# Attention with row maxima written into the score operand by VectorE, and a third operand stack

### What is the reference?

```
h = layernorm(x)
q, k, v = h @ wq, h @ wk, h @ wv          # 32 heads of 16
q, k = rotary(q), rotary(k)
scores = where(causal, q k^T * 0.25, min)
x = x + (softmax(scores) v) @ wo
h = layernorm(x)
p = softmax(h @ W_router^T); top 2 of 8, renormalised
x = x + h @ W_base^T + b_base + 2 * sum_e p_e (h A_e^T) B_e
```

### What was edited?

- The maxima of a group leave PSUM by one VectorE multiplication (`fill`) with minus the 8 x 8 identity: they become 8 rows of the stack, row i holding the negated maxima of query block i and zeros elsewhere. The stack has 8 rows of ones against them, 104 partitions in place of 97. `negate`, `max_rows` and the two transfers of a group (`rows_in`) go.
- The stacks of the groups are 0, 1, 0, 1, 0, 1, 2, 0; stack 2 lies in the room of `k_high`, which is free once all M steps are done.
- Probabilities of group 2 and of those from 4 on have places of their own (`probs`, `tables_k`, `slots`); before, batches b and b + 2 shared one place in every group.
- From group 5 on the scores take four banks of PSUM in turn, before it two. The maxima take banks 2 and 3, other steps 6 and 7.
- `reduce` of the first 512 keys takes both groups of a pair in one instruction.
- `end_weights` becomes six steps (`end_load 0` to `5`).
- The whole plan has a new order.

```diff
-SROWS = 3 * 2 * HD + 1
+SROWS = 3 * 2 * HD + NB
+STACK = (0, 1, 0, 1, 0, 1, 2, 0)
+LATE = 2
+MORE_BANKS_FROM = 5
...
-    swap K 1 1; M 1 1 0; rows 0; V 6 2; negate 0; reduce 2 0 0; add K 1 1; reduce 3 0 0; rows_in 0; rows 1; reduce 2 1 0; M 1 2 0;
...
-    reduce 5 6 0; S 2 0; end_weights; PV 1 1; high K 3 0; mult K 3 1; exp 1 10; M 2 7 0; low K 3 0; PV 1 2; swap Q 3 0; exp 2 0;
-    S 2 1; rows 3; mask 1 3; exp 2 1; S 2 2; reduce 4 6 1; reduce 5 6 1; exp 2 2; S 2 3; add Q 3 0; PV 1 3; reduce 4 7 0; M 2 7 1;
-    exp 2 3; S 2 4; store K 3 0 0; S 2 5; negate 3; reduce 5 7 0; mask 2 0; exp 2 4; rows_in 3; reduce 4 7 1; high Q 3 0; S 2 6;
-    exp 2 5; swap K 3 1; low Q 3 0; rows 4; store K 3 0 1; S 2 7; negate 4; diag 3 1; exp 2 6; rows_in 4; exp 2 7; S 2 8; add K 3 1;
-    reduce 5 7 1; diag 3 0; S 2 9; merge 1 0 2; store Q 3 0 0; rows 5; M 3 0 0; negate 5; mask 2 1; M 3 1 0; store Q 3 0 1;
-    high K 3 1; PV 2 0; reduce 6 0 0; reduce 7 0 0; rows_in 5; low K 3 1; reduce 6 1 0; exp 2 8; PV 2 1; divide 0 0 2; exp 2 9;
-    store K 3 1 0; S 2 10; M 3 2 0; exp 2 10; mask 2 2; store K 3 1 1; S 3 0; S 3 1; load 4; mask 2 3; PV 2 2; exp 3 0; PV 2 3;
...
+    diag 3 1; store Q 3 0 0; K 3 1 3; S 1 7; mult K 3 1; end_load 0; S 1 8; exp 1 7; M 2 3 0; end_load 1; exp 1 8; mask 1 1; S 1 9;
+    M 2 4 0; swap K 3 1; end_load 2; exp 1 9; rows 2; S 1 10; store Q 3 0 1; mask 1 2; reduce 4 3 0; PV 1 1; add K 3 1; end_load 3;
+    reduce 5 3 0; PV 1 2; end_load 4; exp 1 10; reduce 4 4 0; M 2 4 1; load 3; mask 1 3; high K 3 1; PV 1 3; low K 3 1; fill 2;
+    merge 1 0 2; rows 3; S 2 0; store K 3 1 0; S 2 1; exp 2 0; store K 3 1 1; fill 3; exp 2 1; S 2 2; end_load 5; exp 2 2; S 2 3;
+    divide 0 0 2; exp 2 3; S 2 4; WT 0; S 2 5; mask 2 0; WT 1; PV 2 0; WT_low 0; WT 2; WT 3; WT_low 1; reduce 5 4 0; reduce 4 4 1;
...
-            def load_rows(g):
-
-                s = g % STACKS
-                sp.wait_ge(rows_read, rows_turn[g] + 1)
-                slot_free(sp, g)
-                for pair in range(PAIRS):
...
-                    sp.dma_start(dst.bitcast(F32), src.bitcast(F32)).then_inc(rows_loaded[s], 16)
...
-            def negate(g):
-
-                act.wait_ge(rows_filled, rows_turn[g] + 1)
-                if g >= 2:
-                    act.wait_ge(rows_loaded[(g - 2) % STACKS], 32 * ((g - 2) // STACKS + 1))
-                nc.scalar.activation(max_rows[:, g % 2], ps[0:NB, shared_bank("rows", g), 0:P], ACT.Copy, scale=-1.0).then_inc(rows_read, 1)
...
+            def fill_rows(g):
...
+                dve.wait_ge(rows_filled, rows_turn[g] + 1)
+                slot_free(dve, g)
+                heads = ps[0:NB, shared_bank("rows", g), 0:P].rearrange("p (k n) -> p k n", k=PAIRS)
+                dst = stack_of(g)[SROWS - NB:SROWS, :, S:].rearrange("p k (i n) -> p k i n", i=NB)
+                nc.vector.tensor_tensor(dst, heads.unsqueeze(2).broadcast_to([NB, PAIRS, NB, 2 * OWN]),
+                                        own_block.unsqueeze(1).unsqueeze(3).broadcast_to([NB, PAIRS, NB, 2 * OWN]), ALU.mult).then_inc(rows_read, 1)
...
+                    if g % 2 == 0:
+                        bank = MAX_BANK[k // 2 % 2][0]
+                        dve.wait_ge(max_filled, k + 2)
+                        nc.vector.tensor_reduce(max_parts[:, g:g + 2, i - NB // 2], ps[:, bank:bank + 2], AX.X, ALU.max).then_inc(max_read, 2)
```

More of the change, by code:

```diff
@@ L68, in batch_at @@
     return sum(blocks_of(k) for k in BATCHES[j // 2] if k < j)
+BATCH_BLOCKS = tuple(sum(blocks_of(j) for j in js) for js in BATCHES)
+BATCH_AT = tuple(sum(BATCH_BLOCKS[:b]) for b in range(len(BATCHES) + 1))
+OLD_PLACES = (0, 1, 3)
 def unit_blocks(u):
@@ L80 @@
[L80 to L91, removed]
@@ L96 @@
[L96 to L107, removed]
@@ L120 @@
[L120 to L127, removed]
@@ new lines @@
+    K 1 0 0; W_low Q 2; store K 0 1 1; K 1 0 1; K 1 0 2; W_low Q 3; K 1 0 3; V 2 2; ones; mult K 1 0; V 2 3; swap K 1 0; Q 1 0 0;
+    copy_V 2; Q 1 0 1; Q 1 0 2; M 0 3 0; M 0 4 0; reduce 0 3 0; add K 1 0; V 3 0; load 0; reduce 1 3 0; V 3 1; reduce 0 4 0;
+    high K 1 0; V 3 2; low K 1 0; M 0 4 1; V 3 3; reduce 1 4 0; reduce 0 4 1; store K 1 0 0; reduce 1 4 1; M 0 5 0; copy_V 3;
+    store K 1 0 1; M 0 5 1; reduce 0 5 0; Q 1 0 3; load 1; K 1 1 0; K 1 1 1; reduce 1 5 0; reduce 0 5 1; reduce 1 5 1; K 1 1 2;
@@ new lines @@
+    mult Q 1 0; K 1 1 3; M 0 6 0; mult K 1 1; M 0 6 1; V 4 0; V 4 1; reduce 0 6 0; V 5 0; V 5 1; reduce 1 6 0; swap Q 1 0; M 0 7 0;
+    swap K 1 1; add Q 1 0; V 4 2; reduce 0 6 1; V 4 3; reduce 1 6 1; add K 1 1; high Q 1 0; V 5 2; reduce 0 7 0; diag 1 0;
+    store Q 1 0 0; V 5 3; low Q 1 0; copy_V 4; M 0 7 1; diag 1 1; copy_V 5; V 6 0; reduce 1 7 0; reduce 0 7 1; store Q 1 0 1;
+    high K 1 1; V 6 1; reduce 1 7 1; low K 1 1; store K 1 1 0; rows 0; V 6 2; fill 0; V 6 3; store K 1 1 1; M 1 0 0; copy_V 6;
@@ new lines @@
+    M 1 1 0; reduce 2 0 0; K 2 0 0; reduce 3 0 0; reduce 2 1 0; K 2 0 1; reduce 3 1 0; K 2 0 2; K 2 0 3; M 1 2 0; mult K 2 0; M 1 3 0;
+    V 7 0; reduce 2 2 0; V 7 1; swap K 2 0; V 7 2; reduce 3 2 0; V 7 3; add K 2 0; reduce 2 3 0; rows 1; copy_V 7; S 0 0; M 1 4 0;
+    fill 1; exp 0 0; Q 2 0 0; Q 2 0 1; high K 2 0; Q 2 0 2; reduce 3 3 0; Q 2 0 3; low K 2 0; store K 2 0 0; K 2 1 0; reduce 2 4 0;
+    M 1 4 1; S 0 1; store K 2 0 1; mult Q 2 0; S 0 2; exp 0 1; K 2 1 1; exp 0 2; K 2 1 2; swap Q 2 0; S 0 3; K 2 1 3; exp 0 3;
@@ new lines @@
+    S 0 10; add K 3 0; PV 0 1; load 2; reduce 3 6 0; reduce 2 6 1; S 1 0; exp 0 10; mask 0 2; M 1 7 0; reduce 3 6 1; high K 3 0;
+    mask 0 3; PV 0 2; reduce 2 7 0; low K 3 0; PV 0 3; exp 1 0; S 1 1; store K 3 0 0; M 1 7 1; O 0 0 2; reduce 3 7 0; M 2 0 0; S 1 2;
+    reduce 2 7 1; store K 3 0 1; Q 3 0 0; exp 1 1; Q 3 0 1; reduce 3 7 1; Q 3 0 2; exp 1 2; Q 3 0 3; reduce 4 0 0; S 1 3;
+    reduce 5 0 0; S 1 4; exp 1 3; mult Q 3 0; M 2 1 0; M 2 2 0; exp 1 4; S 1 5; mask 1 0; exp 1 5; S 1 6; PV 1 0; swap Q 3 0; exp 1 6;
@@ new lines @@
+    reduce 5 6 0; reduce 4 6 1; M 2 7 0; exp 2 6; reduce 5 6 1; WT 9; S 2 8; WT_low 5; reduce 4 7 0; M 2 7 1; exp 2 7; exp 2 8; S 2 9;
+    reduce 5 7 0; reduce 4 7 1; M 3 0 0; mask 2 1; exp 2 9; S 2 10; WT_low 6; PV 2 1; reduce 5 7 1; exp 2 10; load 4; reduce 6 0 0;
+    rows 4; WT_low 7; M 3 1 0; reduce 7 0 0; fill 4; M 3 2 0; WT_low 8; rows 5; reduce 6 1 0; reduce 7 1 0; mask 2 2; reduce 6 2 0;
+    M 3 3 0; S 3 0; WT_low 9; reduce 7 2 0; S 3 1; exp 3 0; PV 2 2; reduce 6 3 0; exp 3 1; mask 2 3; S 3 2; reduce 7 3 0; M 3 4 0;
@@ new lines @@
+    exp 3 2; S 3 3; reduce 6 4 0; PV 2 3; exp 3 3; S 3 4; O 2 0 2; M 3 4 1; mask 3 0; reduce 7 4 0; S 3 5; reduce 6 4 1; M 3 5 0;
+    reduce 7 4 1; exp 3 4; PV 3 0; reduce 6 5 0; exp 3 5; S 3 6; S 3 7; reduce 7 5 0; exp 3 6; M 3 5 1; M 3 6 0; exp 3 7;
+    reduce 6 5 1; S 3 8; reduce 7 5 1; mask 3 1; S 3 9; exp 3 8; reduce 6 6 0; M 3 6 1; exp 3 9; PV 3 1; mask 3 2; S 3 10;
+    reduce 7 6 0; reduce 6 6 1; PV 3 2; exp 3 10; load 5; fill 5; M 3 7 0; mask 3 3; PV 3 3; reduce 7 6 1; S 4 0; merge 3 0 2; S 4 1;
@@ new lines @@
+    exp 4 0; M 3 7 1; exp 4 1; late_ones; load 6; S 4 2; divide 1 0 2; exp 4 2; S 4 3; exp 4 3; S 4 4; exp 4 4; S 4 5; mask 4 0;
+    exp 4 5; S 4 6; PV 4 0; exp 4 6; reduce 6 7 0; att_high 1 0 2; S 4 7; S 4 8; att_low 1 0 2; exp 4 7; exp 4 8; reduce 7 7 0;
+    reduce 6 7 1; S 4 9; mask 4 1; exp 4 9; S 4 10; reduce 7 7 1; rows 6; mask 4 2; exp 4 10; load 7; PV 4 1; fill 6; mask 4 3;
+    PV 4 2; PV 4 3; rows 7; O 4 0 2; S 5 0; fill 7; S 5 1; S 5 2; S 5 3; exp 5 0; WO 0 0 2; exp 5 1; exp 5 2; S 5 4; exp 5 3; S 5 5;
@@ L179, in preln_block @@
     rows_turn = {s[0]: k for k, s in enumerate(order("rows"))}
-    assert order("negate") == order("rows")
+    assert order("fill") == order("rows")
     shared = [s for s in plan if s[0] == "rows" or (s[0] == "V" and s[2] == 0) or (s[0] in ("K", "Q") and s[3] == 0)]
@@ L222, in preln_block @@
             stack = own("stack", [P, STACKS, PAIRS, S + 2 * NQ], F32R)
+        with ExitStack() as stage:
+            own("to_k_high_too", [P, 2 * KT * S + 2 * 3 * KT * D])
+            late_stack = own("late_stack", [P, PAIRS, S + 2 * NQ], F32R)
         with ExitStack() as stage:
@@ L272, in preln_block @@
         q_low_parts = nc.dram_tensor("q_low_parts", [KT, P, 2 * NQ], F32).ap()
-        T_BANK, SCORE_BANK, MAX_BANK, WARM_BANK = (0, 1, 4), (0, 1), ((4, 5), (2, 6)), 5
-        O_BANK = [7] * (GROUPS - 1) + [3]
+        T_BANK, MAX_BANK, WARM_BANK = (0, 1, 4), ((4, 5), (2, 3)), 5
+        O_BANK = [7, 7, 7, 7, 7, 7, 7, 6]
         WO_BANK, BASE_BANK = (4, 5), (0, 1)
+        score_banks = [0, 1] * (NU * MORE_BANKS_FROM // 2) + [0] * (NU * MORE_BANKS_FROM % 2)
+        FEW_BANKS = len(score_banks)
+        score_banks += [k % 4 for k in range(FEW_BANKS, NU * GROUPS)]
         def score_bank(g, u):
-            return ps[:, SCORE_BANK[score_turn[g, u] % len(SCORE_BANK)]]
+            return ps[:, score_banks[score_turn[g, u]]]
```

(117 more changed lines are left out.)

95 lines of the change are left out of this document (58 added, 37 removed).

### Where does the old version spend its time?

The page is one execution under the profiler, slowest core; times in us unless marked ns, Lnnn a source line. Parts: engine busy times, 40 slices in busy tenths (PEclk is TensorE's granted clock), DMA queues, the critical chain, the costliest instruction groups (busy, mean ns, idle before and its releaser), DMA issues.

```text
span 226.0 us, 3341 instructions; the slowest of 8 cores (217.9 to 226.0 us)
## 1 busy us (share of the span) xinstructions
PE 181.8 (80%) x1134; PEld 115.5 (51%) x1134; DVE 120.1 (53%) x308; ACT 85.2 (38%) x176; POOL 87.5 (39%) x109
## 2 busy tenths in 40 slices
PE   7768699999999999999982089801999889883693
...
DVE  0379615985875699668883015600850032057673
ACT  2158534201312253262550146600644764761110
...
PEclk9979979999999999999978555875556996999599
DMA  5999721267992228940999112089509137000002
GB/s 137 257 336 275 260 50 46 96 139 175 214 248 72 40 56 181 181 124 0 217 358 285 51 64 78 5 174 215 121 0 183 30 62 152 0 3 0 0 0 93
DMA packets 11648, 28.12 MB, mean 124 GB/s; under 512 B 1648, under 2 KB 1776, under 8 KB 11248
## 3 DMA queue, kind: packets, MB, share of 16 engines
...
q10 hardware_dynamic: 432, 0.60, 1.1%
...
## 4 chain that ended last, share of the span: by engine, by line
PE 64%; DMA 15%; issue 6%; ACT 5%; DVE 4%; SPq 3%; POOL 1%; ACTq 0%; DVEq 0%
PE ps L932 29%; PE ps L1013 13%; PE ps L1039 9%; DMA probs<-wv 8%; PE ps L987 8%; DMA stack<-max_rows 7%; ACT probs L646 5%; PE ps L1051 3%; SPq L398 1%; PE ps L1069 1%; PE ps L1060 1%; DVE small L835 1%; DVE y L913 1%; DVE x L831 1%; POOL w_hl L500 1%
## 5 line engine op out<-in xcount | busy, mean ns | idle before, releaser
L1013 PE MATMUL ps<-stack 97*128 97x512 f32 (+7 forms) x128 | 42.5, 414 | 27.2 <-ACT probs L646 15.4
L646 ACT ACTIVATE probs<-ps 128x384 f32<-128x384 f32 (+3 forms) x88 | 43.2, 518 | 55.5 <-PE ps L1013 35.3
L1013 PEld LDWEIGHTS ps<-stack 97*128 97x128 f32 x128 | 23.4, 220 | 45.8 <-ACT probs L646 28.5
L535 POOL TENSOR_SCALAR_AFFINE_SELECT probs<-probs 128x256 f32<-128x256 f32 x32 | 14.6, 456 | 63.1 <-ACT probs L646 63.1
L932 PE MATMUL ps<-xT,w_hl 128*128 128x512 f32 (+1 forms) x144 | 37.7, 407 | 0.0
L932 PEld LDWEIGHTS ps<-xT,w_hl 128*128 128x128 f32 x144 | 26.9, 194 | 6.1 <-issue 1.8
L932 PE MATMUL ps<-w_hl,xT 128*128 128x512 f32 x96 | 27.8, 424 | 2.0 <-POOL w_hl L500 2.0
L1039 PE MATMUL ps<-probs,v_all 128*32 128x96 f32 (+7 forms) x512 | 25.9, 341 | 0.0
L797 DVE CUSTOM_DVE_ANT_0 junk<-ps,max_mask 128x128 bf16<-128x128 f32 (+3 forms) x32 | 14.2, 486 | 19.2 <-PE ps L987 19.2
L789 DVE TENSOR_REDUCE max_parts<-ps 128x1 f32<-128x512 f32 x32 | 20.7, 683 | 5.2 <-PE ps L987 5.0
L807 DVE SCALAR_TENSOR_TENSOR sums<-ps,cst,sums 128x256 f32<-128x256 f32 (+1 forms) x5 | 2.1, 426 | 37.9 <-PE ps L1039 37.9
(11 more groups left out here) (100 smaller groups left out, 215.4 us busy)
## 6 DMA issues: line engine op xcount, KB each, us to landing
...
```

The source lines that it names most:

```text
L535: nc.gpsimd.affine_select(both, both, [[0, 2], [0, GH], [PER_BATCH, OWN]], ALU.is_ge, 0.0, base=PER_BATCH - 1, channel_multiplier=-1).then ...
L646: nc.scalar.activation(dst, src, ACT.Exp, scale=SCALE).then_inc(exp_done, 1)
L1013: last = mm(bank[:, at:at + cols], stack[0:SROWS, s, pair, j * P:(j + 1) * P], stack[0:SROWS, s, pair, S + 2 * OWN * j:], start=at == 0, s ...
```

### How fast was the old version?

| | before |
|---|---|
| median of 3 runs | 231.65 us (228.09 to 232.99) |
| the profiled execution: time / span of its slowest core | 227.75 / 226.0 us |
| spans of the 8 cores | 217.9 to 226.0 us |
| granted TensorE clock, by core | 0.829 to 0.859 |
| busy: TensorE, VectorE, ScalarE, GpSimd | 181.8, 120.1, 85.2, 87.5 us |
| VectorE: multiplication of 128 x 1024 elements out of PSUM (L752), mean | 1.223 us |
| VectorE: maximum over 128 x 512 elements out of PSUM (L789), mean | 0.683 us |
| share of the chain that ended last: TensorE, DMA | 64%, 15% |

### Did it help?

Change in run time: -11.5%.

| | before | after |
|---|---|---|
| median (runs) | 231.36 us (4) | 203.7 us (4) |
| range | 228.09 to 232.99 | 203.24 to 209.51 |
| ratio, 95% interval | | 0.8855, 0.8608 to 0.9102 |
| profiled execution: span of the slowest core | 226.0 us | 201.6 us |
| spans of the 8 cores | 217.9 to 226.0 us | 192.1 to 201.6 us |

A forecast was written before the change was run, and what follows sets the result against it. The prediction took TensorE to set the time until about 113 us, then two standstills. From 231.65 us it took 20.7 us of waits and 8 us of clock, giving 203 us, range 194 to 215.

The forecast's parts named there:

- The two waits, 20.7 us: After about 113 us, TensorE's waits behind group 3's maxima and group 4's stack load both go, 20.7 us.
- Clock, 8 us gained: Around the two waits, TensorE's busy time at granted 0.60 and 0.50 shortens by 12.8 us at full clock, 8 counted.
- Banks, homes and third stack, "a few us at most": In the last groups these remove waits, a few us at most; the new order may lose as much.
- VectorE's write, 1.22 us each, mostly hidden: Eight writes of about 1.22 us on VectorE, little used after 113 us; two may show before groups 0 and 1.
- The way to no gain: ScalarE waits 15.23 us for an end weight, group 4's load is 10.7 us late, writes cost 5 us: about 236 us.

### Why was the prediction right in its sum and wrong in two of its terms?

The time was forecast as 203 us (194 to 215) and came out as 203.7. The main cause is that two long waits of TensorE went: in the median of the cores its idle time fell from 41.0 to 18.7 us. The second cause is that the scores of the last three groups take four banks of PSUM in turn in place of two, which is worth 10 to 12 us. Between them lies a gain of clock that was forecast at 8 us and for the most part did not come. Clock here is the granted clock of TensorE, a share of 2.4 GHz; 0.50 is 1.2 GHz.

- **The two waits, 20.7 us: right.** One came from the small row transfers issued behind the end weights, which held ScalarE and through it TensorE; the other from a stack load held up in the queue behind a row transfer that was not yet allowed. TensorE's idle time in the work after 104 us fell from 36.4 to 11.5 us on the slowest core. With the negation and the row transfers put back into the new kernel it took 218.48 us, with one wait of 17.8 us on the slowest core (14.3 to 17.9 us on the eight) for the row of maxima. With VectorE's write put alone into the old kernel both long waits went and it took 221.4 us, 10.5 us less.
- **What the queue's order alone would have brought: not part of the forecast.** In the old kernel, with the end weights behind group 3's row and group 4's load ahead of group 5's row, the time was 219.62 us, about 12 us less. The first wait went; group 4 still waited 9.3 us, since its load now met the end weights and the stores.
- **Clock, 8 us gained: the term that was mis-sized.** The forecast took the granted 0.50 and 0.60 around the waits for their consequence and expected the full clock once they were gone. TensorE's busy time on the slowest core is 182.0 us after 181.8, and in the median of the cores 179.3 after 182.5: 3.2 us less, and 1.2 us more (183.7 us on cores 4 to 7) where all of the change but the four banks was in. The premise was right for the old order: with only the two steps of the queue moved, the old kernel's clock from 113 to 129 us rose from between 0.50 and 0.73 to between 0.79 and 0.89, by core, and the median busy time fell by 4.5 us. But with VectorE's write as the only change it rose by 4.8 us, as the clock fell at other times. And the new order has a fall of its own: on its slowest core it runs at 0.50 from about 113 to 160 us, although TensorE works 27.9 of the 28.4 us from 129.0 to 157.4. The fall stands behind a short stop, in which TensorE waits 1.4 us for VectorE's write; with that write moved earlier the stop stayed, as a wait of 1.6 us for a maximum, and the time was 204.09 us. So whether the stop brings the fall is open. In the old kernel, too, the clock fell ahead of the first long wait, came back, and fell again within it, as these windows (stretch, us, busy time of TensorE, its weight loads, VectorE, ScalarE, GpSimd, then granted clock, DMA share, GB/s) show.

```profile
112.00:116.00 4.00, 3.18 (x28) 1.75 (x28) 3.85 (x11) 3.53 (x10) 2.05 (x3) 1.00 1.05 336
116.00:120.00 4.00, 3.82 (x39) 1.88 (x37) 3.35 (x11) 0.26 (x1) 1.60 (x2) 0.58 0.90 306
120.00:124.00 4.00, 0.00 (x0) 0.00 (x0) 0.70 (x3) 0.00 (x0) 0.00 (x0) 0.85 0.96 299
124.00:128.00 4.00, 0.00 (x0) 0.00 (x0) 0.00 (x0) 0.00 (x0) 0.00 (x0) 0.50 0.32 90
```

  TensorE was busy 3.82 of 4 us while it was granted 0.58; the wait begins after that. So the low clock around a wait is not all the wait's doing, and taking the wait away gives back only a part of it, if any.
- **Banks, homes and third stack, "a few us at most": mis-sized.** With two score banks to the end, as the only thing undone, the kernel took 215.44 us, 11.7 us more; with two stacks as well 218.71 us. With two banks the scores of the last two groups take 15.6 us in place of 11.6 on cores at full clock. These 4.0 us are the handover between TensorE and ScalarE, in stops of at most 0.4 us that had looked too small to be priced. The rest is not settled. On the slowest core of that execution these scores take 17.9 us, as its clock falls from 1.00 to 0.59 within them, but that two banks bring this fall is not shown. With two stacks TensorE waits 2.0 to 4.0 us for a stack load. The new homes of the probabilities and the new order were not measured alone.
- **VectorE's write, 1.22 us each, mostly hidden: right in size, wrong in place.** Eight took 1.22 us each. TensorE waited 2.0 us for them in two places, 1.4 us of it for the write of group 2 and none before the scores of group 0 or 1, where the forecast had them.
- **The way to no gain did not come about.** ScalarE has no wait for an end weight on the slowest core, and none over 0.8 us on another, and group 4's load was issued at 125.08 us, long before its use. Its time was also added up wrongly: laid on the forecast, its terms give 203 + 15.2 + 10.7 + 5 = 233.9 us, not 236.

In medians of the cores (of cores 4 to 7 where the banks stayed two) all but the banks brought 41.0 - 22.0 = 19.0 us less idle time and 1.2 us more busy time; the banks 3.3 us less idle and 4.4 us less busy time; together 25.5 us of the 25.8 us between the spans. The forecast had 20.7 us of waits and 8 us of clock. That the sum came out to the microsecond is luck: the missing price of the banks stood in for a gain of clock that did not come with the waits.
